# Feed-forward low-rank weights loaded during the state update, low-rank product by batch

## The diff under test

The loads of gA, uA, gB and uB, and then of the down weights and the output scale, wait for the update of the first batch's x and not for x_ok; gsc, the down weights and the output scale have counts of their own (gsc_in, fd_in, gs_ok, fd_ok, da_ok). ScalarE casts gA, uA, gB and uB before it copies the transposed tiles, and dA and dB after. GpSimd corrects gA and uA before its part of the normalisation, and dB, dA and dsc at block 2 of its loop. The low-rank product is made batch by batch, each batch with gate and up side by side in one bank, and scaled and split by batch.

```diff
--- before.py
+++ after.py
@@ -226,7 +226,9 @@
         small_in = signal("small_in", 16)
         mst_in = signal("mst_in", 16 * 4)
         rat_in = signal("rat_in", 16 * 11)
-        ff_in = signal("ff_in", 16 * 8)
+        gsc_in = signal("gsc_in", 16)
+        ff_in = signal("ff_in", 16 * 4)
+        fd_in = signal("fd_in", 16 * 3)
         q_in = [signal("q_in%d" % i, 16 * DC) for i in range(3)]
         mix_in = signal("mix_in", 16 * 2)
         w_in = [signal("w_in%d" % i, 16) for i in range(WS)]
@@ -300,14 +302,17 @@
         qi_ok = signal("qi_ok", 2)
         di_ok = signal("di_ok", F0)
         fh_ok = signal("fh_ok", 1)
-        fb_ok = signal("fb_ok", 2)
+        fd_ok = signal("fd_ok", 1)
+        fb_ok = signal("fb_ok", 1)
+        gs_ok = signal("gs_ok", 1)
+        da_ok = signal("da_ok", 1)
         chi_ok = signal("chi_ok", 1)
         ah_hi = signal("ah_hi", 1)
         al_ok = signal("al_ok", 1)
         xhl_ok = signal("xhl_ok", NT)
-        la_ok = signal("la_ok", 1)
-        ug_ok = signal("ug_ok", 1)
-        us_ok = signal("us_ok", 1)
+        la_ok = signal("la_ok", B)
+        ug_ok = signal("ug_ok", B)
+        us_ok = signal("us_ok", B)
         f_ok = signal("f_ok", F0)
         lc_ok = signal("lc_ok", F0)
         gp_ok = signal("gp_ok", F0)
@@ -435,16 +440,18 @@
                 sp.dma_start(v("dq")[:, f0:f1, :], a["dq"][f0 * P:f1 * P, :].rearrange("(f p) d -> p f d", p=P))\
                   .then_inc(q_in[2].sem, 16)
             sp.wait_ge(*m3_ok(0, 1))
-            sp.dma_start(v("gsc")[:, :, :], a["gsc"]).then_inc(ff_in.sem, 16)
-            sp.wait_ge(*x_ok(0, 1))
+            sp.dma_start(v("gsc")[:, :, :], a["gsc"]).then_inc(gsc_in.sem, 16)
+            sp.wait_ge(*xw_ok(0, 2))
+            sp.wait_ge(*ah_ok(1, 1))
+            sp.wait_ge(*w1_ok(1, 2))
             for n in ("gA", "uA"):
                 sp.dma_start(v(n + "raw")[:, :, :], a[n]).then_inc(fa_in.sem, 16)
             for n in ("gBraw", "uBraw"):
                 sp.dma_start(v(n)[0:3 * R0, :], a[n]).then_inc(ff_in.sem, 16)
                 sp.dma_start(v(n)[3 * R0:4 * R0, :], a[n][0:R0, :]).then_inc(ff_in.sem, 16)
-            sp.dma_start(v("dBraw")[:, :], a["dBraw"]).then_inc(ff_in.sem, 16)
-            sp.dma_start(v("dAraw")[:, :, :], a["dAraw"]).then_inc(ff_in.sem, 16)
-            sp.dma_start(v("dsc")[:, :], a["dsc"].partition_broadcast(P)).then_inc(ff_in.sem, 16)
+            sp.dma_start(v("dAraw")[:, :, :], a["dAraw"]).then_inc(fd_in.sem, 16)
+            sp.dma_start(v("dBraw")[:, :], a["dBraw"]).then_inc(fd_in.sem, 16)
+            sp.dma_start(v("dsc")[:, :], a["dsc"].partition_broadcast(P)).then_inc(fd_in.sem, 16)
 
             def mix_weights(k):
                 sp.dma_start(v("mw")[:, :], a["mw%d" % k]).then_inc(mix_in.sem, 16)
@@ -759,14 +766,16 @@
             def feed0():
                 transposes(2, xn, xn_ok, 1)
 
-                pe.wait_ge(*xhl_ok(0, NT))
                 pe.wait_ge(*al_ok(0, 1))
-                for m, n in enumerate(("gA", "uA")):
-                    for c in range(DC):
-                        for p, part in enumerate(("xh", "xl")):
-                            mm = pe.matmul(ps[:, 5 + 2 * m, :], v(n)[:, c, :], v(part)[:, c, :],
-                                           start=(c == 0 and p == 0), stop=(c == DC - 1 and p == 1))
-                mm.then_inc(la_ok.sem, 1)
+                for b in range(B):
+                    pe.wait_ge(*xhl_ok(0, NT if b else 3))
+                    for m, n in enumerate(("gA", "uA")):
+                        for c in range(DC):
+                            for p, part in enumerate(("xh", "xl")):
+                                mm = pe.matmul(ps[:, 4 + b, m * S:(m + 1) * S], v(n)[:, c, :],
+                                               v(part)[:, c, b * S:(b + 1) * S], start=(c == 0 and p == 0),
+                                               stop=(c == DC - 1 and p == 1))
+                    mm.then_inc(la_ok.sem, 1)
                 for f in range(F0):
                     w = F0W[f]
                     fs = slice(f * P, f * P + w)
@@ -780,13 +789,14 @@
                                 pe.matmul(ps[0:w, 2 * m + f % 2, :], v(n)[:, c, fs], v(part)[:, c, :],
                                           start=(c == 0 and p == 0), stop=(c == DC - 1 and p == 1))
                     if f == 0:
-                        pe.wait_ge(*us_ok(0, 1))
-                        pe.wait_ge(*fb_ok(0, 2))
+                        pe.wait_ge(*us_ok(0, B))
+                        pe.wait_ge(*fb_ok(0, 1))
                     for m, n in enumerate(("gB", "uB")):
                         mm = pe.matmul(ps[0:w, 4 + 2 * m + f % 2, :], v(n)[:, fs], v("us")[:, m, :],
                                        start=True, stop=True)
                     mm.then_inc(f_ok.sem, 1)
                 pe.wait_ge(*lc_ok(0, F0 - 1))
+                pe.wait_ge(*da_ok(0, 1))
                 for f in range(F0):
                     w = F0W[f]
                     pe.wait_ge(*hl_ok(0, f + 1))
@@ -1251,35 +1261,39 @@
                 rat_write(k, 1)
 
             def feed0():
+                act.wait_ge(*fa_in(0, 16 * 2))
+                for n in ("gA", "uA"):
+                    ins = act_copy(v(n)[:, :, 0:3 * R0], v(n + "raw")[:, :, :])
+                ins.then_inc(ah_hi.sem, 1)
+                act.wait_ge(*ff_in(0, 16 * 4))
+                for n in ("gB", "uB"):
+                    ins = act_copy(v(n)[:, :], v(n + "raw")[:, :])
+                ins.then_inc(fh_ok.sem, 1)
                 for t in range(NT):
                     act.wait_ge(*tr_ok(2, t + 1))
                     act_copy(v("xh")[:, :, t * P:(t + 1) * P],
                              ps[:, 4 + t, :].rearrange("p (c q) -> p c q", c=DC)).then_inc(xnT_ok.sem, 1)
-                    if t == 1:
-                        act.wait_ge(*fa_in(0, 16 * 2))
-                        for n in ("gA", "uA"):
-                            ins = act_copy(v(n)[:, :, 0:3 * R0], v(n + "raw")[:, :, :])
-                        ins.then_inc(ah_hi.sem, 1)
-                act.wait_ge(*ff_in(0, 16 * 8))
-
+                act.wait_ge(*fd_in(0, 16 * 3))
                 for r in (0, 2 * R0):
                     act_copy(v("dA")[:, :, r:r + R0], v("dAraw")[:, :, :])
-                for n in ("gB", "uB", "dB"):
-                    ins = act_copy(v(n)[:, :], v(n + "raw")[:, :])
-                ins.then_inc(fh_ok.sem, 1)
-                act.wait_ge(*la_ok(0, 1))
-                act_copy(v("ug")[:, :, :], ps[:, 5:8:2, :], scale=LRS).then_inc(ug_ok.sem, 1)
+                act_copy(v("dB")[:, :], v("dBraw")[:, :]).then_inc(fd_ok.sem, 1)
+                for b in range(B):
+                    act.wait_ge(*la_ok(0, b + 1))
+                    act_copy(v("ug")[:, :, b * S:(b + 1) * S], ps[:, 4 + b, :].rearrange("p (m q) -> p m q", m=2), scale=LRS)\
+                        .then_inc(ug_ok.sem, 1)
                 act.preload_act_table_set("silu_and_others")
 
                 def high(f):
                     act.wait_ge(*hp_ok(0, f + 1))
                     act_copy(v("hh")[0:F0W[f], f, :], v("gp")[0:F0W[f], f % 2, :]).then_inc(hh_ok.sem, 1)
 
-                act.wait_ge(*fb_ok(0, 2))
+                act.wait_ge(*fb_ok(0, 1))
                 for f in range(F0):
                     w = F0W[f]
                     if f == 0:
                         act.wait_ge(*q_in[2](0, 16 * DC))
+                    if f == 5:
+                        act.wait_ge(*da_ok(0, 1))
                     act_copy(v("di")[:, f, :], v("dq")[:, f, :], bias=-QZERO).then_inc(di_ok.sem, 1)
                     act.wait_ge(*f_ok(0, f + 1))
                     if f >= 2:
@@ -1692,12 +1706,15 @@
                     ins = dve.tensor_tensor(v(n)[last, :], v(n + "raw")[last, :], v(n)[last, :].bitcast(F32),
                                             ALU.subtract)
                 ins.then_inc(fb_ok.sem, 1)
-                dve.wait_ge(*ug_ok(0, 1))
                 us, ug = v("us"), v("ug")
                 mid = slice(R0, 2 * R0)
-                step(dve.tensor_copy(us[:, :, :], ug[:, :, :]))
-                dve.tensor_tensor(us[mid, :, :], ug[mid, :, :], us[mid, :, :].bitcast(F32), ALU.subtract)\
-                   .then_inc(us_ok.sem, 1)
+                for b in range(B):
+                    half = slice(b * S, (b + 1) * S)
+                    dve.wait_ge(*ug_ok(0, b + 1))
+                    step(dve.tensor_copy(us[:, :, half], ug[:, :, half]))
+                    dve.tensor_tensor(us[mid, :, half], ug[mid, :, half], us[mid, :, half].bitcast(F32), ALU.subtract)\
+                       .then_inc(us_ok.sem, 1)
+                dve.wait_ge(*gs_ok(0, 1))
                 for f in range(F0):
                     w = F0W[f]
                     gp, up = v("gp")[0:w, f % 2, :], v("up")[0:w, :]
@@ -1992,23 +2009,24 @@
                 rat_write(k, 1)
 
             def feed0():
-                norm(1)
                 pool.wait_ge(*ah_hi(0, 1))
```

(18 more changed lines are left out.)

## The program it belongs to

```python
def _qlinear(x, q, scale, A, Bm):
    w = (q.astype(jnp.float32) - Q_ZERO) * (scale * Q_STEP)[:, None]
    y = jnp.einsum('bsh,oh->bso', x, w)
    return y + LR_SCALE * (x @ A @ Bm)
```

## Where the time went without the edit

| | us |
|---|---|
| median of 3 runs (lowest, highest) | 876.39 (874.10, 881.02) |
| profiled execution, its own time | 885.45 |
| its span | 883.7 |
| TensorE busy (share of the span) | 729.7 (83%) |
| VectorE busy | 525.7 (59%) |
| ScalarE busy | 426.6 (48%) |
| GpSimd busy | 230.5 (26%) |

### Profiler output for the unedited kernel

How to read it: one execution, slowest core, us unless ns; L and a number is a source line. 1 busy time by engine, 2 the same in 40 slices (tenths; PEclk the granted TensorE clock), 3 DMA queues, 4 the chain that set the end, 5 groups by cost and what they waited for, 6 DMA issues and landing times.

```text
span 883.7 us, 13480 instructions
## 1 busy us (share of the span) xinstructions
PE 729.7 (83%) x5154; PEld 459.9 (52%) x5154; DVE 525.7 (59%) x1246; ACT 426.6 (48%) x596; POOL 230.5 (26%) x351
## 2 busy tenths in 40 slices
PE   4899594579998999997978977457899999379788
PEld 3664372368673444444576445243344444159777
DVE  5565837665366866663577165774676666454671
ACT  3684635346422766664133663511376666434331
POOL 6023303332520101003420521251011001425731
PEclk9855578599996999998987557878799999769989
DMA  9900000400003000000020000000400000024201
GB/s 222 389 6 2 0 1 0 111 1 1 0 1 123 2 2 2 2 1 2 0 85 1 1 0 1 0 1 3 165 2 1 2 1 2 2 82 155 95 1 48
DMA packets 19304, 33.51 MB, mean 38 GB/s; under 512 B 3124, under 2 KB 12744, under 8 KB 18984
## 3 DMA queue, kind: packets, MB, share of 16 engines
q1 hardware_dynamic: 19240, 32.65, 11.7%
HBM read 31.60 MB, written 1.05 MB: 37 GB/s over the span
## 4 chain that ended last, share of the span: by engine, by line
PE 69%; DVE 18%; ACT 5%; POOL 3%; issue 3%; DMA 1%; SPq 0%; DVEq 0%; POOLq 0%; ACTq 0%
PE ps L882 8%; PE ps L870 8%; PE ps L907 6%; PE ps L1029 6%; PE ps L780 4%; PE ps L859 4%; PE ps L893 4%; PE ps L984 3%; PE ps L1051 3%; PE ps L821 2%; PE ps L700 2%; PE ps L613 2%; PE ps L718 2%; DVE u L1615 1%; DVE w L1629 1%
## 5 line engine op out<-in xcount | busy, mean ns | idle before, releaser
L1772 DVE CUSTOM_DVE_ANT_0 junk<-ps,mask_q 128x512 bf16<-128x512 f32 x256 | 166.8, 688 | 75.6 <-PE ps L870 74.6
L1339 ACT ACTIVATE px<-ps 128x1024 f32<-128x1024 f32 x128 | 131.0, 1024 | 50.2 <-PE ps L893 46.4
L485 PE MATMUL ps<-identr,xn 128*128 128x128 f32 x128 | 31.5, 395 | 89.4 <-DVE xn L1441 48.3
L870 PE MATMUL ps<-kx,qt 50*128 50x512 f32 x256 | 80.7, 528 | 5.3 <-DVE qst L1772 4.4
L882 PE MATMUL ps<-mask,ident 128*32 128x512 bf16 x1024 | 80.6, 392 | 0.0
L907 PE MATMUL ps<-px,vx 128*32 128x256 f32 x1024 | 78.0, 381 | 1.1 <-ACT px L1339 1.1
L485 PEld LDWEIGHTS ps<-identr,xn 128*128 128x128 f32 x128 | 21.3, 200 | 99.2 <-DVE xn L1441 53.1
L2058 POOL CAST mh<-qst 128x8 fp32r<-128x8 f32 x32 | 6.9, 216 | 227.0 <-DVE qst L1772 227.0
L2109 POOL TENSOR_TENSOR wlo<-wraw,whi 128x1792 fp32r<-128x1792 f32 (+2 forms) x13 | 50.4, 3900 | 58.3 <-ACT whi L1091 58.3
L893 PE MATMUL ps<-qm,kx 50*128 50x512 f32 x256 | 60.3, 412 | 0.0
L870 PEld LDWEIGHTS ps<-kx,qt 50*128 50x128 f32 x256 | 32.8, 194 | 47.9 <-DVE qst L1772 24.9
(11 more groups left out here) (297 smaller groups left out, 1592.0 us busy)
## 6 DMA issues: line engine op xcount, KB each, us to landing
wraw<-in_wg SPq DMA_DIRECT2D x4, 896.0 KB, 4.8
wraw<-in_wu SPq DMA_DIRECT2D x4, 896.0 KB, 5.8
mw<-in_mw SPq DMA_DIRECT2D x2, 1552.0 KB, 6.4
wraw<-in_wd SPq DMA_DIRECT2D x4, 768.0 KB, 4.5
gq<-in_gq SPq DMA_DIRECT2D x4, 688.0 KB, 15.2
uq<-in_uq SPq DMA_DIRECT2D x4, 688.0 KB, 18.4
dq<-in_dq SPq DMA_DIRECT2D x3, 768.0 KB, 21.7
mst<-in_maskT SPq DMA_DIRECT2D x4, 512.0 KB, 10.9
```

The lines of the kernel that those rows point to most:

```text
L485: mm = pe.transpose(ps[:, 4 + t, c * P:(c + 1) * P], src[:, t, c * P:(c + 1) * P], ident)
L870: pe.matmul(ps[:, 4 + h, :], v("qt%d" % (u % 2))[rows(h), p * S + qt * P:p * S + (qt + 1) * P], kx[rows(h), gp, b * S2:(b + 1) * S2], star ...
L1339: act.activation(v("px%d" % (j % 4))[:, :, :], ps[:, bank:bank + 2, :], ACT.Exp)\
L1772: dve.tensor_tensor_reduce(v("junk")[:, h, :], ps[:, 4 + h, :], v("mask_q")[:, qt, :], 1.0, -3.0e38, ALU.add, ALU.max, qst[:, b * QT + qt, ...
```

## On the chip

The changed kernel took 877.81 us beside 880.53 us of the kernel before (medians of 20 runs each, taken together), 2.7 us less, a ratio of 0.997. Run a second time beside the kernel before, on another occasion, it took 874.29 us (median of 12) to 880.75 us (median of 23), 6.5 us less, ratio 0.9929 (0.9901 to 0.9958). So the gain is a few us and no better known than that. The kernel before had looked faster in its first three runs (876.39 us) than it is in twenty.

What follows compares the result with a forecast made beforehand. The prediction took TensorE's wait for the B matrices and low-rank product as the bound: 4.7 us earlier first use, plus 1.46 us of clock, less some 0.3 us sharing, near 5.9; 876.4 less 5.9 is 870.5 us, range 865.5 to 874.5.

Steps and rivals of the forecast that it cites:

- the direction: Whole kernel: 876.4 to 870.5 us; chances 0.2 faster by over 1%, 0.75 within 1%, 0.05 slower by over 1%.
- the cause of the wait: Feed-forward: B matrices cast and corrected only after the last load, low-rank product fit for use at 183.6; TensorE idle 4.4 us.
- 4.7 us for the first use: TensorE's first use of the B matrices: at 179.0 instead of 183.67, 4.7 us earlier.
- The clock's share: Sixteen matmuls after the idle stretch: 5.17 us where the next sixteen take 3.71, so 1.46 us more to gain.
- the first batch's part is split while TensorE multiplies the second: Low-rank product by batch: first part scaled and split during the second's matmuls; second part split by 177.2, TensorE arriving at 179.0.
- The price of narrow matmuls: Low-rank product: 32 matmuls of 256 columns for 16 of 512, at 0.28 us each, end 0 to 1 us later.
- VectorE beside GpSimd: VectorE sharing with GpSimd: some 0.3 us taken off the gain.
- the level it was counted from: Starting time of the kernel before, 876.4 us, from which the 5.9 us gain was subtracted.
- nothing later has slack: After this chain: the whole gain, near 5.9 us, reaches the end of the kernel.

## Looking back

### Why the direction and the cause of the wait were right, and the predicted time too low

**Main cause.** The changed kernel took 877.81 us beside 880.53 us before, and it is faster because TensorE no longer waits for the low-rank product and its B matrices, nor runs at the low clock behind that wait. Before, it stood idle for 4.4 us at their first use. ScalarE waited on one count for eight loads, the output scale's (dsc) last, then cast dA, gB, uB and dB in that order, and VectorE's corrections and its split of the product stood behind these casts. Four lines of the timeline before show it (start, us, engine, line, operation, and in brackets the idle time and what ended it):

```profile
172.93 0.88 ACT L1091 ACTIVATE dA<-dAraw 128x352 fp32r<-128x352 f32 x2 [4.19 <-DMA dsc<-in_dsc]
173.72 1.34 ACT L1091 ACTIVATE gB<-gBraw 128x1376 fp32r<-128x1376 f32 x1
...
176.85 1.58 DVE L1692 TENSOR_TENSOR gB<-gBraw,gB 32x1376 fp32r<-32x1376 f32 x1 [7.39 <-ACT dB L1091]
178.36 2.68 DVE L1692 TENSOR_TENSOR uB<-uBraw,uB 32x1376 fp32r<-32x1376 f32 x1
```

The full change ends the wait: from the first normalisation statistics of the feed-forward to the first use it takes 18.04 us instead of 23.06, 5.0 us less. That was forecast at 4.7 us for the first use less a little for sharing.

**The clock's share: right.** The prediction took 1.46 us for the matmuls that ran at the low clock behind the idle stretch. From the first use to the last block's use the kernel takes 41.69 us instead of 43.50, 1.8 us less, 1.46 of them in the first sixteen matmuls (5.17 to 3.71 us). With 19 useless matmuls put into the idle stretch of the kernel before, which moves the first use by no more than 0.2 us, those sixteen took 3.71 us as well and the kernel had a ratio of 0.9966 (0.9942 to 0.9990). So the fall belongs to the idleness. The granted clock was 1.00 from 175 to 184 us in the kernel before, through the idle stretch, and fell to the 1.2 GHz level at 184, just when the work came back (window, its length, busy time and instructions of PE, PEld, DVE, ACT and POOL, then the granted clock, DMA share, GB/s):

```profile
179.00:184.00 5.00, 0.55 (x2) 0.30 (x2) 4.55 (x3) 0.66 (x2) 2.74 (x2) 1.00 0.00 0
184.00:190.00 6.00, 6.00 (x21) 4.74 (x20) 2.10 (x3) 2.24 (x4) 0.00 (x0) 0.72 0.01 3
```

The Trainium skill, "TensorE: Matmul & The Clock Gate", Part 1, says that the clock's level follows how busy TensorE has been of late; by that rule, the traces agree: the kernel before, idle for 4.4 us, and the one with only the product made by batch, idle for 4.0 us, showed 5.17 and 5.28 us for these sixteen, the others 3.71.

**What the prediction did not separate: which part of the change earns it.** It told the early loads, the order of casts and the product by batch as one. Alone, the early loads reach a ratio of 0.9924 (0.9899 to 0.9948), with 0.6 us of waiting left. With the loads put back to their old place but counts of their own, gB and uB cast ahead of dA, and the product by batch, the ratio is 0.9900 (0.9869 to 0.9931), with no waiting. The product by batch alone gives 1.0009 (0.9980 to 1.0038) and keeps 4.0 us of the wait; taken out of the full change it costs 0.3 us of the stage. So the gain is that the B matrices are ready in time; earlier loads or an unblocked queue of casts (own counts and the new order together, which no run took apart) are each enough, and the product by batch is next to nothing. The forecast that the first batch's part is split while TensorE multiplies the second came true (split from 171.8 to 173.0 us, product until 173.5) and bought little.

**The price of narrow matmuls: the bound right, the price of one too high.** For 32 matmuls of 256 columns in place of 16 of 512 the prediction allowed 0 to 1 us, at up to 0.28 us each at the low clock, from the transposes of 128 columns. They follow each other every 0.21 us at the low clock and 0.12 at the high one, half of the 0.43 and 0.23 us of 512 columns. The 32 took 6.05 us on the chain; the 16 wide ones had taken 5.8, from 169.5 to 175.3 us. Both began at the low clock and ended at the high one.

**VectorE beside GpSimd: right in size, and a saving overlooked.** The sum took off 0.3 us for VectorE sharing with GpSimd. The second batch's update lost 0.4 us: VectorE's operation L1643 took 2.12 us for two (1.85 before) and L1648 1.09 (0.96), beside GpSimd's corrections of gA and uA at 153.6 to 155.1 us. But the same sharing had been in the old chain: the correction of uB took 2.68 us there, beside GpSimd's corrections of dB and dA (2.62 us from 176.97 us, 2.16 us from 179.66), and 1.58 us once those had moved into GpSimd's loop over the blocks; the cast that begins the split of the product took 1.30 us, against 0.69 for the same size when GpSimd was quiet. That saving went unused, as the split then ended 1.7 us before TensorE came to it. The Trainium skill, "SBUF — State Buffer", section "Who interferes with whom", states that a VectorE instruction with two SBUF inputs contends with a GpSimd instruction that reads SBUF. The correction of uB has two such inputs, and its rows agree.

**The step that failed: two terms of the sum, the level it was counted from and "nothing later has slack".** The prediction was 876.4 less 5.9, 870.5 us, with a range of 865.5 to 874.5. The measured 877.81 lies 7.3 us above the forecast.

4.1 of the 7.3 us are the level. The 876.4 was a median of three runs that spread from 874.1 to 881.0 us, and the profiled execution, at 885.45 us, stood above all three; twenty runs gave 880.53 us. The range of 9 us was hardly wider than the 6.9 us over which those three runs lay, though it had to hold the error of the gain and of the level at once.

The other 3.2 us are the gain of the whole kernel: 2.7 us between the two medians of 20 runs, where 5.9 was forecast. A second measurement of the same two kernels gave 6.5 us, so chance has a share in this that these runs can't size. The stage itself did a little more than was forecast: 6.8 us gained in it, less 0.4 lost ahead of it. What failed is that all of this should reach the end, as "nothing later has slack against this chain" had it. In the profile of the kernel before, 723.1 us lie between the first statistics of the feed-forward and the end of the span; in the two profiles of the full change it is 719.3 and 720.2. So only 3.8 and 2.9 us of the 6.8 are left at the end; these are single executions, and that of the kernel before lay 4.9 us above its median. A first part of the loss can be placed. After the stage both profiles of the full change show a low clock of 7 us in the down projection (0.53 and 0.52) where the kernel before had 0.76, and this takes back about 1.5 us: counted from the last step of the first batch's update, the profiled pair shows 6.4 us gained at the end of the 11 blocks (78.5 us before, 72.1 after) and 4.9 us at 253 us, in the down projection (110.8 and 105.9). Other variants lost less: with the loads' early start alone 7.7 us were gained at the end of the span, and with the whole product put back into the changed kernel 6.6 us. Why the full change drew the long stretch twice and other variants a shorter one or none is open, and so is the rest of the loss; no run isolated either.

### What to carry to other kernels

When an engine waits at the first use of several prepared operands, follow the preparation back through every count and every engine's order: a count that covers loads not yet needed, or a cast ahead of the urgent one, can cost as much as a late load, and mending one side may be enough. Price an idle stretch of TensorE with the low clock behind it, here 1.5 us for 4.4 us of idleness. And a gain of half a per cent read from one stage can be right in that stage while the total is not: the 6.8 us of this stage were 3.8 and 2.9 at the end of the span in the two profiles. Take the level from as many runs as there are, and let the range hold its spread and what the clock does behind the stage.

### What the runs showed of the hardware that was not expected

- Useless matmuls in a wait made the kernel faster: 19 of them, 4.3 us, ratio 0.9966 (0.9942 to 0.9990), and the sixteen matmuls behind them took 3.71 us and not 5.17, at the high clock.
- The granted clock did not fall in the idle stretch but at its end: it stood at 1.00 from 179 to 184 us with TensorE busy for 0.55 of 5 us, and sixteen matmuls then took 5.17 us.
- VectorE and GpSimd slow each other a good deal, and not always both: in the kernel before, GpSimd's correction of dB (32 partitions) took 2.62 us, against 1.30 in the loop over the blocks after the change, while VectorE's correction of gB, which had begun 0.1 us before it, kept its 1.58 us. VectorE's next one, of uB, the same size as gB's, began while GpSimd's was running and took 2.68 us.
- A stretch of low clock in the down projection, with TensorE busy throughout, was there or not by variant (0.53, 0.52, 0.76 and 1.00 over 7 us).
